# One exponential for two heads, one bank for P times V, turned maxima in the score ring, later values

## The diff under test

- The exponentials of a unit's two heads are one ScalarE instruction over two adjacent banks. The key scores use banks 3 and 4, or 5 and 6, by turns; a unit's key scores wait for the exponential of two units before.
- P times V has one bank, 7. It is drained by ScalarE after unit 8b + 9, and the first quad of the next sequence waits for the drain; its two halves are issued together.
- All turned maxima, and the mean squares of the first two chunks, are entries of the query scores' ring.
- The values of chunks 2 and 3 leave the start and become ring entries at positions 13 and 21. ScalarE copies them out.
- The last piece of the queries is made one position earlier, and the first part of its keys follows the first exponential.

```diff
-QK_BANKS = [(5, 6), (7, 4), (5, 6), (5, 6), (7, 6)]
-V_BANKS = [6, 7, 7, 5]
+QK_BANKS = [(5, 6), (7, 4), (5, 6), (5, 6), (5, 7)]
+V_BANKS = [6, 7]
-PRE_Q = (-1, -1, 1, 4, 8)
+PRE_Q = (-1, -1, 1, 4, 7)
-PRE_V = (-1, 3, 5, 7)
+PRE_V = (-1, 3)
+LATE_V = (-1, -1, 13, 21)
+KEY_BANKS = 3
+PV_BANK = 7
...
-        items += [("turn", k) for k in range(RING_TURNS) if turn_position(k) == p]
+        items += [("turn", k) for k in range(HALVES) if turn_position(k) == p]
+        items += [("values", c) for c in range(BC, NC) if LATE_V[c] == p]
         items += [("project", c) for c in range(NC - 1) if project_position(c) == p]
-        items += [("square", c) for c in range(EARLY, NC - 1) if square_position(c) == p]
+        items += [("square", c) for c in range(NC - 1) if square_position(c) == p]
...
+def key_bank(u):
+    return KEY_BANKS + u % 2 * 2
...
             def ring_bank(n):
                 if n >= RING:
-                    pe.wait_ge(s_ad, drained(n - RING))
+                    before = ITEMS[n - RING]
+                    if not read_by_scalar(before):
+                        pe.wait_ge(s_ad, drained(n - RING))
+                    elif before[0] == "values":
+                        pe.wait_ge(s_v_out, before[1] + 1)
+                    elif before[0] == "turn":
+                        pe.wait_ge(s_turned, before[1] - RING_TURNS + 1)
+                    else:
+                        pe.wait_ge(s_inv2, 2 * before[1] + 1)
                 return bank[:, n % RING, :]
...
             def key_scores(u):
-                if v + 1 >= RING:
-                    pe.wait_ge(s_e, v + 1 - RING + 1)
+                if u >= 2:
+                    pe.wait_ge(s_e, u - 1)
...
-                        mm = nc.tensor.matmul(bank[:, RING + (v + r) % RING, t * N:(t + 1) * N],
+                        mm = nc.tensor.matmul(bank[:, key_bank(u) + r, t * N:(t + 1) * N],
...
             def p_times_v(q, t):
-                    pe.wait_ge(s_e, 4 * q + 4)
+                    pe.wait_ge(s_e, 2 * q + 2)
...
-                        pe.wait_ge(s_turned, 2 * b + 1 - RING_TURNS + 1)
+                        pe.wait_ge(s_od, b)
...
                 if u >= LAG:
-                    p_times_v((u - LAG) // 2, (u - LAG) % 2)
+                    q, t = divmod(u - LAG, 2)
+                    if q % 4 or t:
+                        if t and q % 4 == 0:
+                            p_times_v(q, 0)
+                        p_times_v(q, t)
                 if p % 4 == 0 and 4 <= p <= UNITS:
                     turn_maxima(p // 4 - 1)
+                for c in range(BC, NC):
+                    if p == LATE_V[c]:
+                        values(c)
...
-                for par in range(2):
-                    v = 2 * u + par
-                    act.wait_ge(s_b, v + 1)
-                    nc.scalar.activation(p_exp[:, u % 4, par, :, :],
-                                         bank[:, RING + v % RING, :].rearrange("p (t q) -> p t q", t=KT),
-                                         ACT.Exp, scale=D ** -0.5).then_inc(s_e, 1)
+                act.wait_ge(s_b, u + 1)
+                nc.scalar.activation(p_exp[:, u % 4, :, :, :],
+                                     bank[:, key_bank(u):key_bank(u) + 2, :].rearrange("p r (t q) -> p r t q", t=KT),
+                                     ACT.Exp, scale=D ** -0.5).then_inc(s_e, 1)
+                if u == 0:
+                    first_part_k(4)
...
-                if u % G == LAG and G < u < G * (B - 1):
+                if u % G == 1 and G < u:
                     drain_output(u // G - 1)
```

More of the change, by code:

```diff
@@ L110, in ring_items, with read_by_scalar @@
             items += [("scores", p, 0), ("scores", p, 1)]
-        items += [("turn", k) for k in range(RING_TURNS) if turn_position(k) == p]
+        items += [("turn", k) for k in range(HALVES) if turn_position(k) == p]
+        items += [("values", c) for c in range(BC, NC) if LATE_V[c] == p]
         items += [("project", c) for c in range(NC - 1) if project_position(c) == p]
-        items += [("square", c) for c in range(EARLY, NC - 1) if square_position(c) == p]
+        items += [("square", c) for c in range(NC - 1) if square_position(c) == p]
     return items
+def read_by_scalar(what):
+    return what[0] == "values" or what[0] == "turn" and what[1] >= RING_TURNS or what[0] == "square" and what[1] < EARLY
 ITEMS = ring_items()
@@ L146, in drained, with written @@
 def drained(n):
[L148 to L158, removed]
+    return sum(not read_by_scalar(what) for what in ITEMS[:n + 1])
+def written(n):
+    return drained(n)
+def key_bank(u):
+    return KEY_BANKS + u % 2 * 2
 def build(nc, x_t, small, mask, front_w, back_w, out_t):
@@ L362, in stacks_of @@
                     if c >= STACKS:
-                        sp.wait_ge(s_b, 2 * BC * G * (c - STACKS + 1))
+                        sp.wait_ge(s_b, BC * G * (c - STACKS + 1))
                     else:
@@ L495, in _ @@
                 if k >= 2:
-                    pool.wait_ge(*((s_a, item("turn", k - 2) + 1) if k - 2 < RING_TURNS else
+                    pool.wait_ge(*((s_a, written(item("turn", k - 2))) if k - 2 < RING_TURNS else
                                    (s_turn, k - 2 - RING_TURNS + 1)))
@@ L580, in query @@
                 if e == 4:
-                    pe.wait_ge(s_v_out, 3)
+                    pe.wait_ge(s_rest[0], 4)
                 nc.tensor.matmul(bank[:, QK_BANKS[e][0], at], qkv_w[:, 0:C], h[:, c % 2, at],
@@ L590, in key @@
                     pe.wait_ge(s_v_out, 1)
-                if e >= 3:
+                if e == 3:
                     pe.wait_ge(s_rest[1], e)
+                if e == 4:
+                    pe.wait_ge(s_v_out, 2)
                 nc.tensor.matmul(bank[:, QK_BANKS[e][1], at], qkv_w[:, C:2 * C], h[:, c % 2, at],
@@ L601, in values @@
                     pe.wait_ge(s_inv, 9)
[L602 to L605, removed]
+                out = bank[:, V_BANKS[c], :] if c < BC else ring_bank(item("values", c))
                 for t in range(0, CH, C):
-                    mm = nc.tensor.matmul(bank[:, V_BANKS[c], t:t + C], h[:, c % 2, t:t + C],
+                    mm = nc.tensor.matmul(out[:, t:t + C], h[:, c % 2, t:t + C],
                                           qkv_w[:, 2 * C:3 * C], start=True, stop=True)
@@ L642, in turn_maxima @@
             def turn_maxima(k):
[L643 to L653, removed]
+                turned, done = ring_bank(item("turn", k)), s_a if k < RING_TURNS else s_turn
                 pe.wait_ge(s_mp, 2 * (k + 1))
@@ L668, in mean_square_2 @@
             def mean_square_2(c):
[L669 to L673, removed]
+                squares, done = ring_bank(item("square", c)), s_squares if c < EARLY else s_a
                 pe.wait_ge(s_sq2, c + 1)
@@ L681, in zero_outputs @@
                     pe.wait_ge(s_rest[i], NP)
-                for i in range(2):
-                    nc.tensor.matmul(bank[:, 6 + i, :], zero_row[:, :], ones_row[:, :], start=True, stop=True)
+                nc.tensor.matmul(bank[:, PV_BANK, :], zero_row[:, :], ones_row[:, :], start=True, stop=True)
             def key_scores(u):
@@ L687, in key_scores @@
                 c, at = b // BC, (b % BC) * N
-                v = 2 * u
                 if u % 4 == 0:
@@ L694, in key_scores @@
                 if u == 1:
-                    pe.wait_ge(s_v_out, NC)
-                if v + 1 >= RING:
-                    pe.wait_ge(s_e, v + 1 - RING + 1)
+                    pe.wait_ge(s_v_out, 1)
+                    pe.wait_ge(s_rest[0], NP)
+                    pe.wait_ge(s_rest[1], NP - 1)
+                if u >= 2:
+                    pe.wait_ge(s_e, u - 1)
                 for t in range(KT):
@@ L704, in key_scores @@
                                               tile_position=(r * HEAD_ROWS, 0))
-                        if t == KT - 1:
-                            mm.then_inc(s_b, 1)
+                mm.then_inc(s_b, 1)
             def p_times_v(q, t):
@@ L717, in p_times_v @@
                         pe.wait_ge(s_zeros, b // BC + 1)
+                        pe.wait_ge(s_v_out, b // BC + 1)
                     if quad == 0 and b >= 1:
-                        pe.wait_ge(s_turned, 2 * b + 1 - RING_TURNS + 1)
+                        pe.wait_ge(s_od, b)
                 for j in range(4):
                     first = (4 * quad + j) * V_WINDOW - side * V_AT
-                    mm = nc.tensor.matmul(bank[32 * j:32 * j + V_WINDOW, 6 + b % 2, half * N:(half + 1) * N],
+                    mm = nc.tensor.matmul(bank[32 * j:32 * j + V_WINDOW, PV_BANK, half * N:(half + 1) * N],
                                           v_all[:, b, t, :, :].rearrange("p h w -> p (h w)")[:, first:first + V_WINDOW],
@@ L768, in mlp_in @@
                 if n == 1:
-                    pe.wait_ge(s_e, 2 * UNITS)
+                    pe.wait_ge(s_e, UNITS)
                 for i, out in enumerate(slot_banks(n)):
@@ L778, in mlp_out @@
```

(34 more changed lines are left out.)

## The program it belongs to

```python
def block(x, c, mask):
    x = x + attention(adaln(x, c), mask)     # qkv, scores * 8**-0.5, masked softmax, P @ V, proj
    x = x + mlp(adaln(x, c))                 # silu(x1) * x2, 128 -> 2 * 512 -> 128
    return x

def adaln(x, c):                             # RMS norm, scale and shift from the condition
    norm = maximum(norm2(x) * C ** -0.5, 1e-6)
    return x / norm * norm_w * clip(silu(c) @ scale_w.T + scale_b + 1, 0.1, 10)[:, None] + shift[:, None]
```

## Where the time went without the edit

| what | value |
|---|---|
| median time | 171.61 us |
| span of the profiled execution | 171.6 us |
| TensorE busy | 150.7 us (88%) |
| VectorE busy | 141.4 us (82%) |
| ScalarE busy | 133.4 us (78%) |
| GpSimd busy | 83.4 us (49%) |
| row maxima on VectorE, 128 of them | 81.7 us |
| exponentials on ScalarE, 128 of them | 69.2 us |

### Profiler output for the unedited kernel

One profiled execution on the slowest core, in us unless ns is written; L12 is line 12 of the kernel. 1 busy time (PEld: TensorE's weight loads), 2 busy tenths in 40 slices (PEclk: granted clock), 3 DMA queues, 4 the chain that ended last, 5 costly groups with the idle time before them and its releaser, 6 DMA issues.

```text
span 171.6 us, 3688 instructions
## 1 busy us (share of the span) xinstructions
PE 150.7 (88%) x1312; PEld 76.3 (44%) x1312; DVE 141.4 (82%) x236; ACT 133.4 (78%) x249; POOL 83.4 (49%) x135
## 2 busy tenths in 40 slices
PE   7878769979979899899979899888789999998992
PEld 7654235523433344333323333332225876785870
DVE  8776997776989999977999887994653999968992
ACT  8489873795879799977999978999779774797640
POOL 8339948246528344554437541226200474536660
PEclk9999995796999999999999999999999999999999
DMA  4867461527302263722022021030120210010103
GB/s 113 188 251 223 131 184 36 155 72 209 102 0 69 65 173 112 209 74 63 0 69 63 6 75 49 8 101 27 63 61 0 83 43 2 0 61 0 61 4 122
DMA packets 15336, 14.28 MB, mean 83 GB/s; under 512 B 2718, under 2 KB 14422, under 8 KB 15318
## 3 DMA queue, kind: packets, MB, share of 16 engines
q1 hardware_dynamic: 13910, 13.12, 25.5%
q0 software_dynamic: 1408, 0.93, 2.1%
HBM read 4.34 MB, written 3.15 MB: 44 GB/s over the span
## 4 chain that ended last, share of the span: by engine, by line
PE 43%; DVE 17%; ACT 15%; issue 12%; POOL 6%; DMA 5%; SPq 0%; DVEq 0%; POOLq 0%; ACTq 0%
PE bank L722 11%; ACT p_exp L1016 11%; PE bank L635 8%; DVE neg_max L1165 7%; POOL gated_lo L538 5%; PE bank L701 5%; DMA q_stack<-max_rows 4%; PE bank L607 2%; PE bank L593 2%; PE bank L666 2%; PE bank L675 2%; PE bank L772 2%; PE bank L582 1%; DVE k_stack L1075 1%; PE bank L773 1%
## 5 line engine op out<-in xcount | busy, mean ns | idle before, releaser
L1165 DVE TENSOR_REDUCE neg_max<-bank 128x2 f32<-128x512 f32 x128 | 81.7, 686 | 10.3 <-PE bank L635 9.7
L1016 ACT ACTIVATE p_exp<-bank 128x512 f32<-128x512 f32 x128 | 69.2, 594 | 11.9 <-PE bank L701 10.9
L722 PE MATMUL bank<-p_exp,v_all 128*25 128x256 f32 x512 | 41.2, 396 | 0.5
L635 PE MATMUL bank<-k_stack,q_stack 62*128 62x256 bf16 x256 | 26.2, 282 | 7.1 <-DVE neg_max L1165 4.7
L538 POOL TENSOR_TENSOR gated_lo<-rs,gated_hi 128x512 fp32r<-128x512 f32 x14 | 18.4, 1312 | 26.4 <-ACT gated_hi L1045 25.0
L701 PE MATMUL bank<-q_stack,k_stack 64*128 64x256 bf16 x256 | 25.4, 273 | 5.4 <-ACT p_exp L1016 4.4
L515 POOL DMA_DIRECT2D q_stack<-max_rows x32 | 17.7, 555 | 20.5 <-ACT max_rows L965 15.7
L635 PEld LDWEIGHTS bank<-k_stack,q_stack 62*128 62x128 bf16 x256 | 8.4, 95 | 33.9 <-DVE neg_max L1165 29.4
L701 PEld LDWEIGHTS bank<-q_stack,k_stack 64*128 64x128 bf16 x256 | 11.3, 96 | 13.8 <-ACT p_exp L1016 7.8
L722 PEld LDWEIGHTS bank<-p_exp,v_all 128*25 128x25 f32 x512 | 9.5, 102 | 15.8 <-issue 8.1
L499 POOL CAST max_parts<-neg_max 128x16 bf16<-128x16 f32 x16 | 3.1, 196 | 26.2 <-DVE neg_max L1165 26.2
(11 more groups left out here) (116 smaller groups left out, 223.3 us busy)
## 6 DMA issues: line engine op xcount, KB each, us to landing
q_stack<-parts SPq DMA_DIRECT2D x18, 128.0 KB
k_stack<-parts SPq DMA_DIRECT2D x18, 128.0 KB
o_rows<-o_sb SPq DMA_DIRECT2D x8, 256.0 KB, 2.1
o_den<-o_rows SPq DMA_DIRECT2D x8, 128.0 KB, 3.2
o_num<-o_rows SPq DMA_DIRECT2D x8, 128.0 KB, 3.1
out_t<-o_num SPq DMA_DIRECT2D x8, 128.0 KB, 1.9
back<-back_w SPq DMA_DIRECT2D x1, 832.0 KB, 9.0
x_sb<-x_t SPq DMA_DIRECT2D x3, 256.0 KB, 7.0
```

Source lines behind the costliest of these rows:

```text
L635: mm = nc.tensor.matmul(scores[r][:, t * N:(t + 1) * N], q_stack[rows, c % STACKS, g, at + t * 128:at + (t + 1) * 128], k_stack[rows, c % ...
L722: mm = nc.tensor.matmul(bank[32 * j:32 * j + V_WINDOW, 6 + b % 2, half * N:(half + 1) * N], v_all[:, b, t, :, :].rearrange("p h w -> p (h ...
L1016: nc.scalar.activation(p_exp[:, u % 4, par, :, :], bank[:, RING + v % RING, :].rearrange("p (t q) -> p t q", t=KT), ACT.Exp, scale=D ** -0 ...
L1165: nc.vector.tensor_reduce(out=neg_max[:, k % 2, :, par, g], in_=bank[:, n % RING, :].rearrange("p (t k) -> p t k", t=KT), axis=AX.X, op=AL ...
```

## Expected

It took VectorE, with no time to catch up after bubbles, to bound the loop. From 171.6 us it added 3.9 and took off 1.6 and 1.0, about 173; it predicted 172.9 us, range 168 to 177.

## On the chip

The kernel now needs 3.6% more time.

The changed kernel takes 177.28 us, the median of four runs (177.11 to 177.43), against 171.35 us for the kernel before beside it: a ratio of 1.0359, 95% interval 1.0308 to 1.0411. Medians here count every run, while ratios and intervals leave out the slow executions, so that the two can differ a little.

A forecast was written before the change was run, and what follows sets the result against it.

The forecast's parts named there:

- The bubble behind each ring entry: In the loop, query scores after a ring entry wait for both maxima before it, leaving VectorE empty about 0.43 us.
- The part of the bubbles that would hide in old idle time: From 55 to 115 us, about half of VectorE's present 5.1 us idle would remain beside 6.5 us of bubbles.
- the sum: Whole kernel: 171.6 + 3.9 - 1.6 - 1.0, about 173 us.
- The values' move: Near 31 us, a chunk of values worth 1.58 us leaves the chain of waits, counted as 1.6 us less.
- The exponential: On ScalarE, one instruction of 1,024 elements takes 1.00 to 1.05 us, against 1.08 us for two back to back.
- ScalarE's gain: In the loop, 0.03 to 0.08 us less per unit, 2 to 5 us of ScalarE over 64 units.
- The end of the loop: From 116 to 130 us, ScalarE is busy 11.68 of 14 us and VectorE hardly matters: 1 us back.
- The strongest way to the other side: ScalarE and TensorE limit more of the loop, bubbles hide, 3 and 2.5 us are kept: 166.5 us; chance of faster 0.35.
- ScalarE's slack: Between 55 and 115 us, ScalarE is busy 53.65 of 60 us; no engine has more than 6 us of slack.

## Afterwards

### Why the prediction had the direction and missed the size

The main cause of the loss is the turned maxima in the three-bank ring of the query scores. With them (and the two early mean squares) alone moved into the ring, the kernel was 2.73% slower, 176.13 us against 171.09, of 3.59% for the whole change. With all of the change kept but the exponentials apart and bank 6 given from the key scores to the ring, it took 171.65 us; the same kernel with bank 6 left to the keys took 178.42, by the ratios 6.5 us more; a part of that is that positions without a turned maximum gained too, 1.20 us for 1.25 to 1.32. So it is not the transposes, the copies on ScalarE or the order of work that cost the time, but that a ring of three has no bank to spare for an entry that VectorE doesn't reduce.

A position, in what follows, is the time from the first maximum of one unit to the first of the next.

- **The bubble behind each ring entry was foreseen, and mostly right.** The forecast was that after such an entry the next query scores wait for both maxima ahead of them, and VectorE stands empty for 0.43 us. It stood empty for 0.56 us, and a position with a turned maximum grew from 1.31 to 1.85 us, by 0.54. The 0.43 was read from the start of the scores to the start of the reduction (0.41 in the trace after, 92.61 to 93.02). The way from the end of a reduction to the start of the scores, some 0.15 us, was left out of it. In the other direction, the forecast counted some 15 entries between 55 and 115 us, where there are 14 at most, and two of these, the mean squares, cost nothing (2.21 us before, 2.18 after).
- **The part of the bubbles that would hide in old idle time was put twice too high.** The forecast let 2.6 of 6.5 us vanish into idle time that VectorE already had. With the turned maxima alone in the ring, the ten positions with one between 21 and 61 grew by 5.17 us, and four positions with old waits (34, 45, 46, 50) gave 1.33 back. In the whole change, positions 21 to 61 took 64.80 us for 58.29: 6.5 us more, where the sum had 3.9 for nearly the same stretch. The turned maxima brought 5.15 of it, the values at position 21 0.96, the halves of each sequence's first P times V (its first quad), now issued together, 1.80, and the old waits took 1.33 off. That the total equals the forecast's 6.5 us of bubbles is luck.
- **The values' move had the wrong sign, and is the largest single error.** The forecast took 1.6 us off for values that leave the start, and put 0.43 back for a bubble. Moved alone, they made the kernel 1.06% slower (0.58 to 1.54%), 172.78 against 170.88 us, which makes some 3 us of error, 1 us of it at position 21 and so in the stretch above too. The 1.58 us was a row from a stretch mostly at the low clock, 1.2 GHz (mean granted clock 0.59 between 26 and 34 us); the same eight matmuls take 1.09 us at the full clock further on. And at the full clock they cost little where they stood: in a kernel that kept them at the start and had a granted clock of 1.00 there (only the quad's halves were changed), positions 5 to 7 took 1.80, 1.24 and 1.99 us, just as in the changed kernel, and position 8 took 2.59 for 1.99. So the move took off some 0.6 us at most. The move back was priced as bubbles, without the 1.09 us of TensorE, during which no scores are made: the two positions took about 1 us more each.
- **One part was not seen.** A single P times V bank must be drained before the next sequence, so the two halves of the first quad are issued together, 1.06 us in one piece, and the scores behind them come late: 1.62 us for 1.32. Alone this made the kernel 0.45% slower (0.12 to 0.78%), 0.8 us.
- **The exponential was priced well.** One instruction was put at 1.00 to 1.05 us against 1.08 for two, and took 1.02 us; the sum had nothing for ScalarE's gain. Taking the two apart again, in the changed kernel, cost 0.65%, which the intervals don't separate from nothing.
- **The end of the loop gave what was forecast.** At the last reductions the profiled kernel was 4.9 us behind the old one, at the end 3.7, so 1.2 us came back where 1.0 was expected.
- **The strongest way to the other side didn't happen.** It needed ScalarE and TensorE to limit more of the loop than VectorE. Before the change they did hold more of the chain that ended last (TensorE 43%, ScalarE 15%, VectorE 17%), but the change itself moved it: 41% is VectorE's after, and 4% ScalarE's. Its 166.5 us should have been 166.1 by its own terms, 171.6 - 3 - 2.5, and ScalarE's slack, put at no more than 6 us, was 6.35; neither changes the argument.

The Trainium skill, in "Perfetto Trace Analysis", section "Optimization Strategy", says that the same gap coming back on the engine that should be saturated can mean that SBUF or PSUM ran out for the next tile. This case's trace agrees: the gap of 0.56 us comes with the turned maxima, and with one more PSUM bank in the ring the kernel took 6.5 us less. The same page of the Trainium skill, section "Optimizing Scalar/DVE Operations", gives ScalarE about 51 ns of overhead per instruction that reads PSUM, and says that larger instructions can help if the engine is saturated. The trace agrees with the size, 1.08 us for two and 1.02 for one, 0.06 us; and ScalarE was not saturated, waiting 19.8 us for key scores.

### What to carry to other kernels

Count a ring's banks as a schedule: an entry that the reader of the ring doesn't read takes one of its places for a turn, and a ring of three with such an entry is for that turn a ring of two. Here that was 0.54 us at a position without other waits, and 2.73% of the time for fourteen of them. When a change frees a bank in one group and fills places in another, ask which group's engine sets the pace; here one bank moved from the key scores to the query scores was worth 6.5 us. And price a piece of work that moves where it lands, at the clock it will have there and with its own length on the engine it delays, not only where it leaves; a length read at the low clock is not what its old place gives back at the full one.

### What the runs showed of the hardware

With four banks in the ring of the query scores, VectorE's reductions started 0.60 us apart and an undisturbed position took 1.20 us, where three banks gave 1.25 to 1.32 with the same length of one instruction (685 and 686 ns). So the old loop's pace, taken in the forecast for VectorE's own limit, was itself a little held up by the ring.
